# Relative cross-attention: transfers of relative keys and of bands, each split into a send and a fetch and interleaved in SyncE's queue

### What does this kernel compute?

```python
# L1_xattn: H = 16 heads of D = 64, context of 375 = TEXT 77 + IMG 16 + AUD 282, MAXREL = 16
q = _heads(x @ Wq)
k = _heads(ctx_t @ Wk)
v = _heads(ctx_t @ Wv)
sim = jnp.einsum('bihd,bjhd->bhij', q, k) * SCALE
dist = jnp.clip(jnp.arange(TEXT)[None, :] - jnp.arange(nq)[:, None], -MAXREL, MAXREL) + MAXREL
k2 = rel_k[dist]
sim = sim + jnp.einsum('bihd,ijd->bhij', q, k2) * SCALE
attn = jax.nn.softmax(sim, axis=-1)
out = jnp.einsum('bhij,bjhd->bihd', attn, v)
out = out + jnp.einsum('bhij,ijd->bihd', attn, rel_v[dist])
...
out = out + stream(Wk_ip, Wv_ip, ctx_i) * (jnp.tanh(alpha) + 1.0)
out = out + stream(Wk_ap, Wv_ap, ctx_a) * (jnp.tanh(beta) + 1.0)
out = out.reshape(b, nq, INNER)
return out @ Wo + bo
```

### What was edited?

The two functions that did a round trip each are split in a send and a fetch. In the loop the send of relative keys (in quads 2 and 3) and the send of the last quad's text probabilities come first, the two fetches after. The two halves of the relative keys get a semaphore each; at the start both halves are sent before either is fetched. The differences of relative values, which are placed beside the values at the start, stand in `low_part` instead of `rel`, so ScalarE's first copy into `rel` no longer waits for their placing, and VectorE's first write of `low_part` does.

```diff
--- before.py
+++ after.py
@@ -2064,7 +2064,8 @@
         k_loaded = [[buf.sem(f"k_loaded{i}{quad}") for quad in range(NQ)] for i in range(2)]
         v_loaded = [buf.sem(f"v_loaded{i}") for i in range(2)]
         raw, taken_act, taken_dve = buf.sem("raw"), buf.sem("taken_act"), buf.sem("taken_dve")
-        rel_out, skew_loaded = buf.sem("rel_out"), [[buf.sem(f"skew_loaded{i}{j}") for j in range(2)] for i in range(2)]
+        rel_out = [buf.sem(f"rel_out{i}") for i in range(2)]
+        skew_loaded = [[buf.sem(f"skew_loaded{i}{j}") for j in range(2)] for i in range(2)]
         scores_raw, text_ready, max_ready, exps_done, inverse_ready = (buf.sem(n) for n in (
             "scores_raw", "text_ready", "max_ready", "exps_done", "inverse_ready"))
         probs_ready, low_raw, low_ready = buf.sem("probs_ready"), buf.sem("low_raw"), buf.sem("low_ready")
@@ -2112,42 +2113,50 @@
 
         @block.sync
         def _(sp):
-            def turn_rel(b, half):
+            def send_rel(b, half):
                 for i in (2 * half, 2 * half + 1):
                     wait_taken(sp, ("rel", b, i))
                 heads = slice(half * NP, half * NP + NP)
-                wide = store["rel"][b % 2]
                 if b >= 2:
                     sp.wait_ge(max_ready, NP * (b - 1))
-                sp.dma_start(wide[:, heads, 0:WIDE], rel[:, heads, :]).then_inc(rel_out, 16)
-                sp.wait_ge(rel_out, 16 * (2 * b + half + 1))
+                sp.dma_start(store["rel"][b % 2][:, heads, 0:WIDE], rel[:, heads, :]).then_inc(rel_out[half], 16)
+
+            def fetch_rel(b, half):
+                wide, heads = store["rel"][b % 2], slice(half * NP, half * NP + NP)
+                sp.wait_ge(rel_out[half], 16 * (b + 1))
                 source = bass.AP(tensor=wide.tensor, offset=(b % 2) * S * H * FULL + half * NP * FULL + S - 1,
                                  ap=[[H * FULL - 1, S], [FULL, NP], [1, TEXT]])
                 sp.dma_start(skew[:, b % 2, heads, :], source).then_inc(skew_loaded[b % 2][half], 16)
 
-            def turn_band(n):
+            def send_band(n):
                 sp.wait_ge(probs_ready, 2 * n + 2)
-                to = spread_of(n)
-                sp.dma_start(to[:, :, PAD:PAD + TEXT], probs[:, n % PROBS, :, 0:TEXT]).then_inc(spread_out, 16)
+                sp.dma_start(spread_of(n)[:, :, PAD:PAD + TEXT], probs[:, n % PROBS, :, 0:TEXT]).then_inc(spread_out, 16)
+
+            def fetch_band(n):
                 sp.wait_ge(spread_out, 16 * (n + 1))
-                source = bass.AP(tensor=to.tensor, offset=(n % PROBS) * S * 4 * SPREAD,
+                source = bass.AP(tensor=spread_of(n).tensor, offset=(n % PROBS) * S * 4 * SPREAD,
                                  ap=[[4 * SPREAD + 1, S], [SPREAD, 4], [1, REL - 1]])
                 sp.dma_start(probs[:, n % PROBS, :, BAND_AT + 1:IMG_AT], source).then_inc(band_loaded[n % PROBS], 16)
 
             sp.wait_ge(rel_v_ready, 1)
             for i in range(2):
                 sp.dma_start(v[BAND_AT:IMG_AT, i, 0, :].rearrange("p (h n) -> p h n", h=H),
-                             rel[0:REL, 0, 0:DH].rearrange("p (a n) -> p a n", a=1).broadcast_to([REL, H, DH])).then_inc(
+                             low_part[0:REL, 0, 0:DH].rearrange("p (a n) -> p a n", a=1).broadcast_to([REL, H, DH])).then_inc(
                     rel_v_placed, 16)
-            turn_rel(0, 0)
-            turn_rel(0, 1)
-            for n in range(QUADS):
+            send_rel(0, 0)
+            send_rel(0, 1)
+            fetch_rel(0, 0)
+            fetch_rel(0, 1)
+            for n in range(QUADS + 1):
                 b, quad = n // NQ, n % NQ
                 if b + 1 < B and quad >= 2:
-                    turn_rel(b + 1, quad - 2)
+                    send_rel(b + 1, quad - 2)
                 if n >= 1:
-                    turn_band(n - 1)
-            turn_band(QUADS - 1)
+                    send_band(n - 1)
+                if b + 1 < B and quad >= 2:
+                    fetch_rel(b + 1, quad - 2)
+                if n >= 1:
+                    fetch_band(n - 1)
 
         @block.tensor
         def _(pe):
@@ -2304,7 +2313,7 @@
             def take_rel(b, i):
                 wait_raw(act, ("rel", b, i))
                 if b >= 1:
-                    act.wait_ge(rel_out, 16 * (2 * (b - 1) + i // 2 + 1))
+                    act.wait_ge(rel_out[i // 2], 16 * b)
                 first = i // 2 * NP + i % 2
                 nc.scalar.copy(rel[:, first:first + NP - 1:2, :],
                                bank(("rel", b, i))[:S, 0:4 * WIDE].rearrange("p (h n) -> p h n", h=4)).then_inc(taken_act, 1)
@@ -2342,7 +2351,6 @@
             take_x(0)
             take_q(0, 0)
             take_q(0, 1)
-            act.wait_ge(rel_v_placed, 32)
             for i in range(4):
                 take_rel(0, i)
             for piece in range(NCH):
@@ -2408,6 +2416,8 @@
 
             def sum_low(n):
                 dve.wait_ge(probs_ready, 2 * n + 2)
+                if n == 0:
+                    dve.wait_ge(rel_v_placed, 32)
                 nc.vector.tensor_tensor(low_part[:], probs[:, n % PROBS, :, 0:TEXT],
                                         low[:].rearrange("p (a n) -> p a n", a=1).broadcast_to([S, 4, TEXT]),
                                         ALU.mult).then_inc(low_raw, 1)
@@ -2425,7 +2435,7 @@
             for i in range(BANKS):
                 last = nc.vector.memset(ps_r[i][:], 0.0)
             last.then_inc(zeroed, 1)
-            nc.vector.tensor_tensor(rel[0:REL, 0, 0:DH], weights["rel_v"][:], weights["last_v"][:], ALU.subtract).then_inc(
+            nc.vector.tensor_tensor(low_part[0:REL, 0, 0:DH], weights["rel_v"][:], weights["last_v"][:], ALU.subtract).then_inc(
                 rel_v_ready, 1)
             nc.vector.tensor_scalar(rel_wide[:, WIDE - REL:WIDE], rel_k[:, 0:REL], rel_k[:, REL:REL + 1], None,
                                     ALU.subtract).then_inc(rel_k_less, 1)
```

### Where does the old version spend its time?

How to read it: one execution, slowest core, us unless ns; L and a number is a source line. 1 busy time by engine, 2 the same in 40 slices (tenths; PEclk the granted TensorE clock), 3 DMA queues, 4 the chain that set the end, 5 groups by cost and what they waited for, 6 DMA issues and landing times. The chain is left out here.

```text
span 2016.8 us, 48598 instructions
## 1 busy us (share of the span) xinstructions
PE 1721.1 (85%) x16548; PEld 1299.9 (64%) x16548; DVE 1311.0 (65%) x4860; ACT 999.0 (50%) x3354; POOL 760.7 (38%) x1377
## 2 busy tenths in 40 slices
PE   3998998989648898985888698759989999998698
PEld 2665665656325565654888577537777777776687
DVE  2998998989235555553777577446767777777322
ACT  1665665656303443444333355365656676765243
POOL 1333433434221111110111356256666676676122
PEclk9999999999868999997999799879989999999899
DMA  8632423223224222210000000265656666664200
GB/s 231 227 109 82 138 92 134 102 86 116 88 81 128 70 67 73 66 35 1 2 1 1 1 2 2 51 150 136 164 132 165 154 166 155 172 161 105 91 15 19
DMA packets 215731, 190.20 MB, mean 94 GB/s; under 512 B 148300, under 2 KB 190108, under 8 KB 215484
## 3 DMA queue, kind: packets, MB, share of 16 engines
q1 hardware_dynamic: 192764, 136.08, 24.1%
q10 hardware_dynamic: 22720, 51.00, 9.1%
HBM read 94.42 MB, written 76.28 MB: 85 GB/s over the span
## 5 line engine op out<-in xcount | busy, mean ns | idle before, releaser
L2470 POOL TENSOR_SCALAR l1xa_probs<-l1xa_probs,l1xa_inverse,l1xa_gain 112x282 f32<-112x282 f32 (+2 forms) x768 | 343.1, 464 | 195.7 <-DVE l1xa_inverse L2399 195.7
L2325 ACT ACTIVATE l1xa_probs<-l1xa_ps_s,l1xa_neg_max 112x282 f32<-112x282 f32 (+1 forms) x512 | 191.7, 386 | 0.0
L1588 DVE TENSOR_REDUCE l0xa_less_old<-l0xa_ps_r 112x2 f32<-112x750 f32 x128 | 114.3, 935 | 118.3 <-PE l0xa_ps_r L1408 118.3
L2210 PE MATMUL l1xa_ps_r<-all_ident,l1xa_probs 112*96 112x112 f32 (+2 forms) x1024 | 142.0, 289 | 43.5 <-issue 20.5
L2406 DVE COPY l1xa_probsT<-l1xa_ps_r 128x448 f32<-128x448 f32 x256 | 146.3, 618 | 43.9 <-PE l1xa_ps_r L2210 39.8
L1134 POOL TENSOR_TENSOR l0sa_probs<-l0sa_kept,l0sa_exps 128x448 f32<-128x448 f32 x64 | 65.3, 1020 | 277.5 <-issue 210.5
L1078 DVE MATCH_REPLACE8 l0sa_left<-l0sa_top,l0sa_left 128x112 f32<-128x112 f32 x672 | 167.0, 259 | 0.7 <-issue 0.5
L2325 ACT ACTIVATE l1xa_probs<-l1xa_text,l1xa_neg_max 112x77 f32<-112x77 f32 x256 | 93.4, 365 | 128.8 <-DVE l1xa_neg_max L2391 128.8
L2210 PEld LDWEIGHTS l1xa_ps_r<-all_ident,l1xa_probs 112*96 112x96 f32 (+2 forms) x1024 | 113.9, 165 | 66.4 <-issue 22.3
L888 PE MATMUL l0sa_ps_r<-l0sa_audio,ctxp_w_k_audio 128*128 128x282 f32 x512 | 139.5, 412 | 5.5 <-ACT l0sa_values L1030 5.3
L1076 DVE MAX8 l0sa_top<-l0sa_left 128x8 f32<-128x112 f32 x672 | 136.2, 261 | 0.3
(11 more groups left out here) (270 smaller groups left out, 4016.5 us busy)
## 6 DMA issues: line engine op xcount, KB each, us to landing
scratch_k<-l0sa_keys SPq DMA_DIRECT2D x32, 750.0 KB, 4.4
l1xa_kT<-scratch_k ACTq DMA_DIRECT2D x64, 375.0 KB, 4.8
scratch_v_audio<-l0sa_values SPq DMA_DIRECT2D x32, 504.0 KB
scratch_rel<-l1xa_rel SPq DMA_DIRECT2D x32, 444.5 KB, 5.4
l1xa_v<-scratch_v_audio ACTq DMA_DIRECT2D x32, 384.0 KB
l1xa_skew<-scratch_rel SPq DMA_DIRECT2D x32, 269.5 KB, 3.3
scratch_spread<-l1xa_probs SPq DMA_DIRECT2D x64, 134.8 KB, 4.3
l0xa_context<-in_ctxT SPq DMA_DIRECT2D x16, 375.0 KB, 3.6
```

The lines of the kernel that those rows point to most:

```text
L1588: nc.vector.tensor_reduce(less_old[:, b % 2, first:first + NQ + 1:NQ], banks(("query", n, half))[:S, :, 0:CTX], AX_X, ALU.max, negate=True ...
L2210: last = nc.tensor.transpose(out[:width, t * S:(t + 1) * S], probs[:, n % PROBS, h, at:at + width], ident[:S, :S])
L2325: last = nc.scalar.activation(probs[:, n % PROBS, h, to:end], sources[j], ACT.Exp, bias=neg_max[:, n % 2, j, h:h + 1], accum_out=total[:, ...
L2470: last = nc.gpsimd.tensor_scalar(at, at, inverse[:, n % 2, j, h:h + 1], gain[:, j:j + 1], ALU.mult, ALU.mult)
```

### What were the times without the change?

| | |
|---|---|
| time, median of 3 runs | 2013.32 us (2010.32 to 2015.65) |
| time of the profiled execution | 2018.58 us, its span 2016.8 us |
| mean granted clock of TensorE | 0.944 of full speed |
| busy share of the span | PE 85%, DVE 65%, ACT 50%, POOL 38% |
| store of relative keys, us to landing | 5.4, 444.5 KB, 32 of them |
| load of the skew | 3.3, 269.5 KB, 32 |
| store of text probabilities | 4.3, 134.8 KB, 64 |
| load of the band | 2.6, 54.2 KB, 64 |

### Faster or slower?

New time over old: 0.9858, so faster.

The changed kernel takes 1989.71 us (median of 4 runs, 1988.52 to 1991.81), the kernel before beside it 2014.49 us (2010.32 to 2016.49): a ratio of 0.9858, 95% interval 0.9819 to 0.9896, so 24.8 us less. The profiled execution took 1989.34 us, its span 1987.5 us, against a span of 2016.8 us. The mean granted clock rose from 0.944 to 0.955.

The account below looks back on a forecast made before the run. TensorE, the busiest engine in the relative cross-attention stage, was taken to be held up by late bands behind SyncE's serial round trips. 21.5 us plus the 7.0 us wait, together 28, counted at 22, gave 1991 us, likely 1979 to 2007.

Parts of the forecast that it names:

- idle time that the profile gives no releaser for: TensorE before the transposes of probabilities: 20.5 us in 9 waits, read as waits for the band SyncE fetches from HBM.
- the critical band: Late band in quads 2 and 3 of each sequence: to be fetched 5 to 8 us earlier, more than nearly every such wait.
- about 4 us given back: SyncE time that each of quads 2 and 3 regains when the two round trips overlap; no bytes removed.
- The sum: Relative cross-attention stage: missing transposes and the longest wait together 28 us, of which three quarters, 22 us, were counted.
- 43 transposes missing: From 1400 to 1700 us, 557 transposes instead of 600: 21.5 us at 0.5 us each, idle and slow clock together.
- one wait of 7.0 us: TensorE's longest wait for the band, ahead of the 1400 to 1700 us stretch, added to the missing transposes.
- The discount: 28 us cut to an estimated 22, since bands share queues with larger relative keys and part of the low clock may stay.
- The start: Sending both halves early helps the second half and may hold up the first fetch; counted as zero.
- The other side: Relative-key fetch waits for probabilities, bands queue behind 444.5 KB stores, first skew later: about 2021 us; chance of slower 0.04.

### Why was the prediction right?

**The cause, in short.** In the kernel before, SyncE did the transfers of the relative cross-attention strictly one after the other. In quads 2 and 3 of each sequence it stood waiting for the store of relative keys (5.4 us to landing) before it turned to the band of text probabilities, and the band of quad 2 reached TensorE late: 31.8 us of waits before the transposes, in 16 waits, and a lower clock behind several of them. With both stores issued ahead of both loads the band is fetched 6.5 us earlier in the cycle compared, the waits are 4.0 us, and the kernel takes 1989.7 us instead of 2014.5. With the loop's order alone put back, and all else of the change kept, the kernel was back at 1.001 of the time before (interval 0.9984 to 1.0035), and 28.3 us of these waits with it. With the old order kept but the relative keys' round trip cut to an eighth of its bytes, the store landed after 1.8 us and the waits were gone from the third sequence on; it took 1991.1 us where the kernel before took 2006.4 on that chip. So it is the round trip ahead of the band that makes it late, and its being late that cost the time.

**Where the wait is.** The prediction read idle time that the profile gives no releaser for, 20.5 us, as waits for the band's load. That was right, and it was less than the whole: another 11.3 us in 7 waits, which the profile put down to VectorE's sum, vanished as well. TensorE waits there for VectorE's sum and for the band, and the profile names one; these waits stood ahead of the same transposes, one in a sequence, as the nine others did.

**How much earlier.** Forecast were 5 to 8 us for the critical band, from about 4 us given back in each of quads 2 and 3. In the cycle that was compared it was 6.5, but unevenly: 1.7 us in the first part and 4.9 in the second. The stores land later when overlapped: the store of relative keys after 6.7 us instead of 5.4, the store of text probabilities after 6.1 instead of 4.3. The two together still take less than the two in a row.

**The sum.** The most to be had was put at 28 us: 43 transposes missing in 300 us at 0.5 us each, and one wait of 7.0 us (28.5 unrounded). Three quarters were counted, 22 us (21.4), for queues shared and a clock that might stay low. The discount was the term that was off. The two profiled executions differ by 29.3 us in span. Measured from the first store of relative keys of one sequence to that of the next, a sequence took 33.8 us and takes 31.9, 25.1 us over 13 sequences; the cycle ahead of these went from 36.3 to 32.2 us, 4.1 more; the very first became 2.7 us longer, 32.2 instead of 29.5; and 2.8 us lie ahead of the first store and behind the last, 0.9 of them already ahead of the stage, where the change has no part. The clock came back entirely, 0.95, 0.93 and 0.98 to 1.00 in the three windows between 1400 and 1700 us. In the stage from 1345 us on, TensorE's busy time for nearly the same number of matmuls fell by 7.9 us, its idle time by 20.1. The Trainium skill, "TensorE: Matmul & The Clock Gate", section "What's actually happening", says that the throttled clock is the default state and that activity releases it; this trace agrees: behind a wait of 3.92 us the granted clock was 0.50, and from 1400 to 1700 us it held 1.00 once the waits were gone, with no other change to TensorE's work.

That the forecast 22 us lie so near the measured 24.8 is in part luck. The trace that was read took 2018.6 us, 4.1 us above the median of 2014.5, so it showed more to gain than the median kernel had, and the discount that the loop did not need took about that much away again. The count of 43 is coarse besides: at an unchanged pace the changed kernel's own windows of 100 us hold between 192 and 208 transposes.

**The start.** Sending both halves of the relative keys at the start before fetching either was counted at zero, with both directions named. By the traces it costs 2 to 3 us: TensorE waits 16.4 us for its next scores instead of 14.1, since the first load of the skew is queued behind the second store. With the start put back alone the kernel took 1989.5 us, which the spread of the runs doesn't separate from 1989.7.

**The other side.** The prediction's strongest way to no gain had the fetch of relative keys delayed behind a wait for probabilities, bands queued behind the large stores, and the first skew late. SyncE did wait longer for the probabilities (58.4 instead of 19.1 us from 1340 us on), the store of text probabilities did land later, and the first skew came 2 to 3 us later; but the waits for the band did not remain, and the changed kernel shows no wait for the skew after the first sequence. But the danger is real, and I had not priced how near it is. With the band's whole round trip put first and nothing overlapped, the waits for the band were gone and the skew was late in 15 sequences, 58.0 us of waits on VectorE; the kernel took 2030.8 us, 0.75% more than before. The prediction said that the band is late; the fuller statement is that SyncE's chain of waits is too long for two dates in a sequence, and the overlap shortens the chain so that both are kept. The Trainium skill, "DMA: Bandwidth & Descriptors", section "Anatomy of one DMA — SWDGE (gpsimd) path", says that the wait for a semaphore happens on the issuing sequencer, and that most of the fixed cost of about 2 us of a transfer issued by GpSimd is the confirmation of the last byte. This trace agrees on where the wait is: SyncE issues no transfer between a store of relative keys and its landing in the kernel before. The size it does not confirm for transfers issued by SyncE: the store cut to 55.6 KB took 1.8 us in all, from issue to landing.

**Not the whole by half the change.** With the overlap in quad 3 alone the kernel took 1998.4 us, 18.4 us less than the kernel before beside it, and 16.2 us of waits stayed, 7.4 of them in the first three sequences.

### What carries over to other kernels?

Where one queue issues several round trips, store and then load, look for the waits on the store and for who stands behind them: issue all stores that are ready first, and only then wait and load. Such a queue has several dates to keep; changing the order of the round trips without overlapping them may end one wait and begin a costlier one, so list the consumer and the date of each product before reordering. What is gained by ending a wait of TensorE can be counted with the clock at its full level, from a stretch of the same trace that has no such waits.

### What I had not expected of the hardware

- With both stores in flight together each landed later, by about a quarter and two fifths (5.4 to 6.7 us and 4.3 to 6.1 us, medians), at a DMA share of 0.65 to 0.69. It need not be the other store: with the band's whole round trip put first and no two stores together, the store of relative keys, issued right behind the load of the band, took 6.4 us.
- A store of an eighth of the bytes (55.6 instead of 444.5 KB) landed after 1.8 us instead of 5.4, a third.
- In the kernel before, a wait of TensorE of 1.77 us was followed by 16 transposes that took 3.38 us, one of 2.00 us by another such group of 3.38 us, and waits of 1.64 and 1.15 us by groups of 1.99 us, the time at full clock. So waits well under the 3.92 us shown above cost clock too, though not each of them.
- The kernel before scatters more than the changed one: 2008.56 to 2033.33 us over 22 runs on one chip, and a median of 2016.7 us there but of 2006.4 on another. The changed kernel's four runs lie within 3.3 us, those with the start put back within 7.2. With the band's round trip put first, and the skew late instead, nine runs lie within 7.8 us. That the scatter comes from how late the band lands is an inference from this and wasn't measured by itself; the numbers of runs differ too.
